# The experts of a mixture-of-experts decoder layer: both weight copies on ScalarE, the copy of y on VectorE

## The edit

ScalarE copies both parts of a block's weights, one after the other, behind one semaphore; the copy of y from PSUM goes from ScalarE to VectorE, where it stands at the head of a step, ahead of the product of the first half. VectorE's copy of the low part of the weights is gone, and so is its wait for y of the block before last, which the copy of y contains.

```diff
@@ -1168,8 +1168,8 @@
 
         gathered = [sem(f"e_gathered{n}") for n in range(R)]
         scattered = [sem(f"e_scattered{n}") for n in range(R)]
-        w_hi_ok, w_lo_ok, xT_ps, x_hi_ok, x_lo_ok, g_ps, u_ps, sg_ok, h_ok, y_ps, y_ok = (
-            sem(f"e_{n}") for n in "w_hi_ok w_lo_ok xT_ps x_hi_ok x_lo_ok g_ps u_ps sg_ok h_ok y_ps y_ok".split())
+        w_ok, xT_ps, x_hi_ok, x_lo_ok, g_ps, u_ps, sg_ok, h_ok, y_ps, y_ok = (
+            sem(f"e_{n}") for n in "w_ok xT_ps x_hi_ok x_lo_ok g_ps u_ps sg_ok h_ok y_ps y_ok".split())
 
         block = stack.enter_context(nc.Block())
 
@@ -1245,8 +1245,7 @@
             def step(b, j, r, inner=False):
                 par, other = r % 2, 1 - r % 2
                 if inner or b < NB:
-                    pe.wait_ge(w_hi_ok, b + 1)
-                    pe.wait_ge(w_lo_ok, b + 1)
+                    pe.wait_ge(w_ok, b + 1)
                     pe.wait_ge(x_lo_ok, b + 1)
                     for half in range(2):
                         n = b * 2 + half
@@ -1276,14 +1275,16 @@
 
         @block.scalar
         def _(act):
-            at_reg = act.alloc_register("e_hi_at")
-
-            def w_high(b, r):
+            at_reg = act.alloc_register("e_w13_at")
+
+            def take_w(b, r):
+
                 act.reg_load(at_reg, w_at[0:1, ds(b, 1)])
                 at = act.snap(at_reg, min_val=0, max_val=(E - 1) * P)
                 if not isinstance(b, int) or b >= 2:
                     act.wait_ge(u_ps, b * 2 - 2)
-                nc.scalar.activation(w_hi[r % 2][:, :], columns(w_hi_all, at), ACT.Copy).then_inc(w_hi_ok, 1)
+                nc.scalar.activation(w_hi[r % 2][:, :], columns(w_hi_all, at), ACT.Copy)
+                nc.scalar.activation(w_lo[r % 2][:, :], columns(w_lo_all, at), ACT.Copy).then_inc(w_ok, 1)
 
             def x_high(b, r):
                 act.wait_ge(xT_ps, b + 1)
@@ -1295,24 +1296,15 @@
                     act.wait_ge(h_ok, n - 1)
                 nc.scalar.activation(sg[half][:, :], bank[half][:, :], ACT.Silu).then_inc(sg_ok, 1)
 
-            def take_y(b, j, r):
-                act.wait_ge(y_ps, b + 1)
-                if not isinstance(b, int) or b >= R:
-                    act.wait_ge(scattered[r], 16 * BT * j)
-                nc.scalar.activation(y[r][:, :, :].rearrange("p t d -> p (t d)"), bank[4 + r % 2][:, 0:BT * D],
-                                     ACT.Copy).then_inc(y_ok, 1)
-
             for b in range(2):
-                w_high(b, b)
+                take_w(b, b)
                 x_high(b, b)
 
             def step(b, j, r, inner=False):
-                if inner or 2 <= b <= NB + 1:
-                    take_y(b - 2, j + (r - 2) // R, (r - 2) % R)
                 if inner or b < NB:
                     silu(b * 2, 0, not inner and b < 1)
                 if inner or 1 <= b and b + 1 < NB:
-                    w_high(b + 1, (r + 1) % R)
+                    take_w(b + 1, (r + 1) % R)
                 if inner or b < NB:
                     silu(b * 2 + 1, 1, not inner and b < 1)
                 if inner or b + 2 < NB:
@@ -1322,14 +1314,12 @@
 
         @block.vector
         def _(dve):
-            at_reg = dve.alloc_register("e_lo_at")
-
-            def w_low(b, r):
-                dve.reg_load(at_reg, w_at[0:1, ds(b, 1)])
-                at = dve.snap(at_reg, min_val=0, max_val=(E - 1) * P)
-                if not isinstance(b, int) or b >= 2:
-                    dve.wait_ge(u_ps, b * 2 - 2)
-                nc.vector.tensor_copy(w_lo[r % 2][:, :], columns(w_lo_all, at)).then_inc(w_lo_ok, 1)
+            def take_y(b, j, r):
+                dve.wait_ge(y_ps, b + 1)
+                if not isinstance(b, int) or b >= R:
+                    dve.wait_ge(scattered[r], 16 * BT * j)
+                nc.vector.tensor_copy(y[r][:, :, :].rearrange("p t d -> p (t d)"),
+                                      bank[4 + r % 2][:, 0:BT * D]).then_inc(y_ok, 1)
 
             def x_low(b, r):
                 dve.wait_ge(x_hi_ok, b + 1)
@@ -1343,17 +1333,14 @@
                                         sg[half][:, :], bank[2 + half][:, :], ALU.mult).then_inc(h_ok, 1)
 
             for b in range(2):
-                w_low(b, b)
                 x_low(b, b)
 
             def step(b, j, r, inner=False):
                 par = r % 2
+                if inner or 2 <= b <= NB + 1:
+                    take_y(b - 2, j + (r - 2) // R, (r - 2) % R)
                 if inner or b < NB:
-                    if inner or b >= 2:
-                        dve.wait_ge(y_ps, b - 1)
                     hidden(b * 2, 0, par)
-                if inner or 1 <= b and b + 1 < NB:
-                    w_low(b + 1, (r + 1) % R)
                 if inner or b < NB:
                     hidden(b * 2 + 1, 1, par)
                 if inner or b + 2 < NB:
```

## The computation

```python
logits = (flat @ gate_W.T).astype(jnp.float32)
probs = jax.nn.softmax(logits, axis=-1)
top_v, top_i = jax.lax.top_k(probs, K)                     # K = 2 of E = 8
gates = jnp.zeros((T, e), probs.dtype).at[jnp.arange(T)[:, None], top_i].set(top_v)
g = jax.nn.silu(jnp.einsum('td,edf->etf', flat, w1_e))     # D = 128, F = 512
u = jnp.einsum('td,edf->etf', flat, w3_e)
out_e = jnp.einsum('etf,efd->etd', g * u, w2_e)
routed = jnp.einsum('te,etd->td', gates, out_e).reshape(b, s, d)
```

## The kernel as it stood

| | before |
|---|---|
| time, median of three runs | 857.91 us (855.22 to 859.18) |
| the profiled execution | 858.82 us, span 857.1 us |
| PE (TensorE) busy | 716.6 us, 84% |
| DVE (VectorE) busy | 498.7 us, 58% |
| ACT (ScalarE) busy | 441.9 us, 52% |
| POOL (GpSimd) busy | 467.6 us, 55% |
| experts stage, first gather to last scatter | 319.1 to 762.5 us |

### One profiled run, no edit

One profiled execution on the slowest core, in us unless ns is written; L12 is line 12 of the kernel. 1 busy time (PEld: TensorE's weight loads), 2 busy tenths in 40 slices (PEclk: granted clock), 3 DMA queues, 4 the chain that ended last, 5 costly groups with the idle time before them and its releaser, 6 DMA issues. The chain is left out here.

```text
span 857.1 us, 17328 instructions
## 1 busy us (share of the span) xinstructions
PE 716.6 (84%) x5112; PEld 646.3 (75%) x5113; DVE 498.7 (58%) x1645; ACT 441.9 (52%) x1313; POOL 467.6 (55%) x473
## 2 busy tenths in 40 slices
PE   5889999864999986988888988989988888947990
PEld 3667788753788875987877988988877888946880
DVE  3798999953999972433343343333333334415997
ACT  5889999812322213444443444444444444515886
POOL 2478888852111106666666666666666766532322
PEclk8899999965999997999999999999999999977995
DMA  5457555513111401111111111111111112107663
GB/s 169 148 182 228 168 175 159 162 66 118 57 43 50 123 1 48 43 47 44 41 42 46 43 40 43 41 43 44 43 40 43 43 42 43 33 23 192 201 163 108
DMA packets 87237, 72.56 MB, mean 85 GB/s; under 512 B 10066, under 2 KB 72410, under 8 KB 87194
## 3 DMA queue, kind: packets, MB, share of 16 engines
q1 hardware_dynamic: 77808, 53.43, 21.0%
q0 software_dynamic: 9088, 18.63, 8.0%
q10 hardware_dynamic: 298, 0.01, 0.0%
HBM read 50.14 MB, written 21.89 MB: 84 GB/s over the span
## 5 line engine op out<-in xcount | busy, mean ns | idle before, releaser
L1342 DVE TENSOR_TENSOR e_hT<-e_sg,bank 128x512 f32<-128x512 f32 x142 | 97.6, 687 | 261.6 <-PE bank L1239 162.4
L1207 POOL DMA_INDIRECT y_rows<-e_y,dst_tab x142 | 151.8, 1069 | 98.1 <-ACT e_y L1302 64.7
L1237 PE MATMUL bank<-e_x_hi,e_w_hi 128*128 128x256 f32 x568 | 176.8, 311 | 28.0 <-issue 25.5
L1199 POOL DMA_INDIRECT e_xg<-x_rows,src_tab x142 | 141.4, 996 | 72.5 <-issue 39.6
L1238 PE MATMUL bank<-e_x_lo,e_w_hi 128*128 128x256 f32 x568 | 164.9, 290 | 8.4 <-issue 8.2
L1239 PE MATMUL bank<-e_x_hi,e_w_lo 128*128 128x256 f32 x568 | 165.6, 292 | 7.2 <-issue 6.6
L1296 ACT ACTIVATE e_sg<-bank 128x512 f32<-128x512 f32 x142 | 84.6, 596 | 129.2 <-PE bank L1239 80.6
L1269 PE MATMUL bank<-w,e_hT 128*128 x1136 | 141.5, 277 | 2.0 <-issue 1.9
L1237 PEld LDWEIGHTS bank<-e_x_hi,e_w_hi 128*128 128x128 f32 x568 | 112.1, 197 | 35.5 <-issue 31.7
L1269 PEld LDWEIGHTS bank<-w,e_hT 128*128 128x128 f32 x1136 | 134.8, 194 | 3.0 <-issue 2.8
L1239 PEld LDWEIGHTS bank<-e_x_hi,e_w_lo 128*128 128x128 f32 x568 | 111.9, 197 | 13.6 <-issue 13.4
(11 more groups left out here) (168 smaller groups left out, 1547.4 us busy)
## 6 DMA issues: line engine op xcount, KB each, us to landing
yk<-y_rows SPq DMA_DIRECT2D x16, 512.0 KB, 4.4
xT_in<-in_xT_dram SPq DMA_DIRECT2D x16, 256.0 KB, 3.3
x_res<-in_x_dram SPq DMA_DIRECT2D x16, 256.0 KB, 4.0
w_in<-in_L_ffn_w_e_dram SPq DMA_DIRECT2D x16, 256.0 KB, 3.0
c_in<-in_ctx_dram SPq DMA_DIRECT2D x16, 256.0 KB, 2.9
cT_in<-in_ctxT_dram SPq DMA_DIRECT2D x16, 256.0 KB, 3.1
x_rows<-x SPq DMA_DIRECT2D x16, 256.0 KB, 2.4
x2T_cols<-x2T SPq DMA_DIRECT2D x16, 256.0 KB, 2.6
```

The source lines that it names most:

```text
L1199: nc.gpsimd.indirect_dma_start(xg[b % R][:, t, :], None, x2_rows, bass.IndirectOffsetOnAxis(src_tab[:, n:n + 1], 0)).then_inc(gathered[b % ...
L1207: nc.gpsimd.indirect_dma_start(y_rows, bass.IndirectOffsetOnAxis(dst_tab[:, n:n + 1], 0), y[b % R][:, t, :], None).then_inc(scattered[b % ...
L1237: nc.tensor.matmul(at, w_hi[r % 2][:, w], x_hi[r][:, :], start=True, stop=False)
L1342: nc.vector.tensor_tensor(hT[par][:, half * HC:(half + 1) * HC, :].rearrange("p c n -> p (c n)"), sg[half][:, :], bank[2 + half][:, :], AL ...
```

## A guess before measuring

The prediction took GpSimd's loop of gathers and scatters to bound the experts stage. Shorter issues give 71 x 0.2 = 14 us, part lost waiting for landings, so 10 us off about 857 us: 848 us, between 824 and 865 us.

## Measured

Run time went up by 1.5%.

The changed kernel is slower: 869.75 us (median of nine runs, 863.98 to 875.06) against 857.61 us before (ten runs), a ratio of 1.015 with a 95% interval of 1.012 to 1.018. The profiled execution has a span of 869.8 us, 12.7 us more than before.

The account below looks back on a forecast made before the run.

Parts of the forecast that it names:

- What bounds the stage: Experts stage: no engine is busy throughout its 6.2 us blocks; GpSimd's loop of gathers and scatters ends the waits.
- What ScalarE's copy of y waited for: ScalarE's copy of y, experts stage: its 57.3 us wait on something outside the engines, read as an older scatter's landing.
- Moving y is neutral: Experts stage: ScalarE no longer stops ahead of its silu for y's buffer; VectorE stops ahead of its product instead; no size given.
- Shorter issues give 14 us, of which 10 arrive: GpSimd, experts stage: one of four issues a block shortens from 1.25 to 0.99 us, 71 x 0.2 = 14 us, 10 taken.
- The way to a slower time: Experts stage: second silu behind two weight copies delays VectorE's product and TensorE 0.2 us a block, 872 us; slower 0.22.

## Review

### Why the prediction was wrong

The kernel went from 857.61 to 869.75 us, and the main cause of the loss is the place of the copy of y on VectorE. ScalarE had stood waiting for y and copied it 0.07 us after it was ready; on VectorE the copy has the product of the second half and the subtraction for x_lo, both of the step before, ahead of it, and it began 0.46 us after y in the blocks where GpSimd waited for it. The scatter behind it starts later by that, on GpSimd, whose gathers and scatters pace the stage. Shown by runs: with the copy of y alone moved to VectorE the kernel took 878.33 us against 866.05 (ratio 1.0165); with w_lo alone moved to ScalarE 865.14 (0.998); with both moved, but x_lo taken out of the way of the copy, 871.55 against 865.36 (1.007, where the change as it stands has 1.015). The 866.05 and 865.36 us are the kernel before on the chips of these runs.

Point by point:

- *What bounds the stage.* The prediction said the loop of gathers and scatters on GpSimd. That held for their number: with the second gather of a block left out from the ninth block on, three indirect DMAs in place of four, the kernel took 785.03 us against 865.36. It did not hold for the length of an issue, as the fourth point shows.
- *What ScalarE's copy of y waited for.* The prediction read its wait of 57.3 us, put down to no engine, as the landing of an older scatter. That step failed. In the trace's packets of the kernel before a scatter's last packet ends 0.93 us (median) after its issue, and the issue of the scatter in question had ended 18.5 us or more before the copy (blocks 5 to 60). In the trace's semaphore records the copy began within 0.15 us of y in 52 of 56 blocks: it waited for y itself. Read so, it is the link by which TensorE's result releases GpSimd, and the one to be kept short.
- *Moving y is neutral.* The prediction said only that VectorE would stop where ScalarE had stopped, and priced nothing. This step cost the forecast: a wait at the head of a step is harmless on an engine that gets there early, and VectorE got there late. It began the copy right behind x_lo, with no idle time, in 34 of 56 blocks, and with this move alone the kernel was 12.3 us slower. The copy itself also grew from 0.385 to 0.418 us.
- *Shorter issues give 14 us, of which 10 arrive.* The issues did shorten, from 1.08 to 0.99 us a scatter, and GpSimd's work in the stage fell by 16.2 us. The Trainium skill's page "SBUF — State Buffer" (section "SBUF: two separate sides") says that such a VectorE copy locks GpSimd out of a shared port, so that it cannot write descriptors; the trace agrees, the longest scatter issue going from 1.45 to 1.01 us when the copies are gone. The time did not follow. With VectorE's copy of w_lo left out and nothing put in its place the kernel took 860.69 us against 866.05: 5.4 us is all that the longer issues and the copy cost. With the issues as short and w_lo on ScalarE (y left there) it took 865.14 us; there GpSimd's wait ahead of gathers was 40.9 us where the kernel before had 10.2. So this step failed too: the term was sized at 10 us and was worth 0.9 us with the second copy paid.
- *The way to a slower time.* The prediction named the second silu behind two weight copies, at 872 us. The time was near the 869.75 us by luck, as the mechanism was another: with both copies on ScalarE and y left there nothing was lost (865.14 against 866.05 us).

Open: what the loss that remains once x_lo is out of the way (0.7%) consists of. Candidates are the second product ahead of the copy, the copy's own 0.42 us ahead of the next product, TensorE's wait for w_lo, and TensorE's wait for x_lo, 24.7 us of 340, which that run brought in. With the weights copied a block earlier the ratio was 1.008, but there the copy of y came sooner as well.

Open too: how much of the loss comes directly by the late scatter, and how much by TensorE's clock. Between blocks 5 and 60 TensorE ran at the lower of its two levels for 17.1 us before and 37.5 us after, and the stretch took 14.1 us longer. In both traces two matmuls with the copied weights start 120 ns apart at the upper level and 213 ns at the lower (medians). By these figures the clock can have cost 9 us of the 14.1 at most, an estimate that supposes TensorE had work all the time. The clock is not all of the loss: with x_lo out of the way the granted clock was that of the kernel before on the same chip (0.928 against 0.927, means of nine and twelve runs), and 6.2 us were still lost.

### What to carry to other kernels

When a small copy is moved to the less busy engine, look at what stands ahead of it in that engine's order at the moment its input is ready, and at who waits for its output: 0.4 us of delay on the link to the engine that paces the stage cost more than 0.09 us saved on each scatter issue of that engine gave. A wait that the profile puts down to nothing is not evidence for a DMA; compare it with the time at which each candidate was really there. An engine with idle time can still pace a stage: GpSimd was busy 187.81 of 280 us in the kernel before, and one of its four indirect DMAs a block less took the block from 6.16 to 5.07 us.

### What the runs showed of the hardware

By the records, TensorE's results reached the other engines late while GpSimd issued indirect DMAs one behind the other. The kernel before, 567.37 to 570.37 us:

```profile
567.37 0.99 POOL L1199 DMA_INDIRECT e_xg<-x_rows,src_tab  x1 [0.30 <-issue]
...
567.51 0.60 ACT L1296 ACTIVATE e_sg<-bank 128x512 f32<-128x512 f32 x1 [0.71 <-PE bank L1239]
...
567.81 0.28 PE L1239 MATMUL bank<-e_x_hi,e_w_lo 128*128 128x256 f32 x1
...
568.66 0.96 POOL L1199 DMA_INDIRECT e_xg<-x_rows,src_tab  x1 [0.30 <-issue]
...
569.68 0.69 DVE L1342 TENSOR_TENSOR e_hT<-e_sg,bank 128x512 f32<-128x512 f32 x1 [2.38 <-PE bank L1239]
```

The last matmul that the product needs is recorded to end at 568.09 us and the silu at 568.11, but the product starts at 569.68, just as the second gather's issue has ended (569.62), and its semaphore is recorded at 569.59. Over 348 to 725 us, 48% of TensorE's recorded semaphore signals fall in GpSimd's pauses of over 0.4 us, which are 16% of the time, and 5% in the 0.3 us pauses between issues, which are 17%; some come in bursts, five within 0.3 us. Part of that is only that such a pause ends when TensorE's signal comes. But it fits with what the stage does: fewer issues a block, shorter blocks (5.07 us with three), and with shorter issues alone and w_lo on ScalarE no gain, as GpSimd's waits grew from 54.6 to 68.2 us. At the end of the stage, from 735 us on, no gathers are left and GpSimd issues two scatters a block. There the last six signals of y are recorded 0.01 us behind the recorded ends of their matmuls, and blocks 66 to 69 take 4.67 to 4.88 us each. So the recorded ends are not always too early. What holds the signals while gathers run, the issues or the gathers' traffic, no run here tells apart.
